# An LSTM inside a mixture-of-experts layer: gates, cell and state turned round for all of its steps

## The chip, the cores and the metric

The kernel runs on one core of a Trainium2 chip. Its time is the device time of one execution, in microseconds (us): the median of three runs of the kernel before is 828.65 us (828.17 to 831.1). The engines of the core run their own instruction streams and wait for each other by semaphores: PE (TensorE) multiplies matrices and transposes, ACT (ScalarE) applies functions, DVE (VectorE) does elementwise work and reductions, POOL (GpSimd) issues the gathers and scatters by index, SP (SyncE) issues the other transfers.

## The reference, cut to what matters

Four layers follow each other on an input of 32 steps x 128 rows x 128 columns. The change touches the end of the first layer and the start of the second. The first is a mixture of eight experts: each row goes through its two best experts. The second begins with an LSTM over the 32 steps, whose input at step t is what the first layer made of step t:

```
x = x + L0_ffn(L0_cond(x))             # two of eight experts for each row
# L1_cond, the LSTM, over t = 0 .. 31:
a = x[t] @ Wx + b + h @ Wh             # 128 x 512
i, f, o = sigmoid of columns 0:128, 128:256, 256:384;  g = tanh of columns 384:512
c = f * c + i * g
h = o * tanh(c)                        # 128 x 128, the output of step t
x = x + L1_ffn(all h)                  # input and weights quantised; the input's scale is its largest value
```

The quantised layer needs the largest |h| of all 32 steps before it can begin, so nothing of it overlaps the LSTM. Its weights (128 x 1152 in all) are quantised in the kernel in blocks of 32 columns and turned for use.

## The kernel before, in words

The first layer's work is cut into three chunks of 8, 12 and 12 steps. Each chunk's rows are sorted by expert into tiles of 128 rows: 23, 31 and 31 tiles, 85 in all. One loop over slots n does the tiles on all engines, software-pipelined: in slot n PE multiplies tile n by the expert's first matrix (`up0`, two banks of three matmuls of 352 columns), turns the hidden values of tile n-1 (`turn_h0`, line 569) and multiplies those of tile n-2 by the second matrix (`down0`); ACT and DVE carry the values between (`silu`, `hidden0`, `high_h0`, `low_h0`, `keep_y`, `add_y`). Each engine does its share in the order in which the loop's body names it.

A matmul that must be accurate is made of three in the fp32r type: high by high, low by high, high by low. A matmul in plain fp32 is recorded as two instructions.

When a chunk's tiles are done, POOL gathers its rows back by index, two gathers a step, part by part (`SPLIT` lists the parts of each chunk in steps), and DVE adds them up (`combine`); PE turns a part (`turn_x1`, line 548) and the LSTM can take its steps. The 8 steps of chunk 0 are put into every other slot of chunk 1's tiles, the 12 of chunk 1 into those of chunk 2's. The 12 steps of the last chunk (20 to 31) come after all tiles, in a stretch of its own, the tail.

The two places do a step differently. Among the tiles (`lstm_inputs`, `lstm_state`) a bank holds rows by 512 gate columns: the bias comes in by a matmul with ones (line 594), the input by three matmuls of 512 columns (lines 515 to 517), the state by one fp32 matmul of 512 columns (line 601). One ACT instruction makes all four gates (line 1008). Three DVE instructions make the cell, ACT its tanh (line 1014), DVE the state as rows (`state`, line 1499), PE turns that state (`turn_state`, line 605) into the free end of one of the `up0` banks, and DVE copies it (`keep_state`, line 1505) to `hT`, where the next step's matmul and the quantised layer read it. Because that bank's end is used, the second half of `up0` waits for the copy. In the tail everything is turned: weights are the stationary operand, gates lie as columns by rows, each gate is four (two-step) blocks of 128 columns (lines 649 to 651 and 657), ACT makes one gate an instruction with its bias as a column (line 1040), and DVE writes the state straight to `hT` (line 1566). Between the two, the cell is turned once (line 663) and copied (line 1576).

In the tail PE has nothing to do for much of the time and multiplies weights for no use (`keep_awake`, line 638: 36 such matmuls while the first rows come, 2 after each step). The quantised weights `l1_q` are made on DVE between the last four steps (lines 1586 to 1595); after the last step PE turns them, ACT and DVE make their high and low parts (lines 1051 and 1603). Then comes the maximum (`whole_max`, line 1613) and the quantised layer.

Of the kernel before, what the change touches and what calls it, by code (L numbers as in the profile page):

```python
# [5 lines left out]
F32 = mybir.dt.float32  # L6
# [37 lines left out]
SPLIT = [[2, 2, 4], [2, 2, 4, 4], [2, 2, 2, 2, 4]]  # L44
# [11 lines left out]
TAIL_PARTS = {s: p for p, (c, s, n) in enumerate(PARTS) if s not in SLOT_OF}  # L56
SLOTS = max(NTT, max(STEP_AT)) + 2
# [70 lines left out]
def mixer_kernel(nc, x, params, consts, wx, bl, w_up, w_down, l1w, w1, w2, out):  # L128
    ctx = ExitStack()
    with ctx:  # L130
# [7 lines left out]
        def layer(parts):  # L138
# [26 lines left out]
        xs_hi, xs_lo, wx_hi, wx_lo, bl2, ones_r = layer([  # L165
            ("xs_hi", [P, 2, N], F32R), ("xs_lo", [P, 2, N], F32R), ("wx_hi", [P, N], F32R),
            ("wx_lo", [P, N], F32R), ("bl2", [33, N], F32R), ("ones_r", [33, P], F32R)])
        oq_hi, oq_lo, _ = [keep(n, s, d) for n, s, d in [
            ("oq_hi", [P, 3, N], F32R), ("oq_lo", [P, 3, N], F32R), ("lstm_rest", [P, 640], F32)]]
        state2 = keep("state2", [P, P])  # L170
        cell_t = state2
# [32 lines left out]
        def gate_at(s, g, steps_in=1):  # L204
# [25 lines left out]
        (gate_s, sig_s, l1_hi, l1_lo) = [  # L230
            layer1.enter_context(nc.sbuf_tensor(n, s, d)) for n, s, d in [
                ("gate_s", [P, NB * 3 * N], F32), ("sig_s", [P, 2, 3 * N], F32),
                ("l1_hi", [P, 9, P], F32R), ("l1_lo", [P, 9, P], F32R)]]
# [43 lines left out]
        (bl_zeroed, wx_scaled, wx_hi_done, wx_lo_done, h_turned, slot_done,  # L277
         state2_done) = map(sem, [
             "bl_zeroed", "wx_scaled", "wx_hi_done", "wx_lo_done", "h_turned",
             "slot_done", "state2_done"])  # L280
# [84 lines left out]
        def turned_state(s):  # L365

            return GV[2 * (SLOT_OF[s] % 2) + 1 if s in SLOT_OF else 3][:, 3 * P:]

# [3 lines left out]
        def _(sp):  # L372
# [30 lines left out]
            sp.wait_ge(bl_zeroed, 1)  # L403
            sp.dma_start(gact[0:1].rearrange("p g d -> p (g d)"), bl).then_inc(wx_in, 16)
            sp.dma_start(gact[32:33].rearrange("p g d -> p (g d)"), bl).then_inc(wx_in, 16)
# [65 lines left out]
        def _(pe):  # L471
# [79 lines left out]
            def up0(n):  # L551
# [35 lines left out]
            def lstm_inputs(s):  # L587
# [15 lines left out]
            def turn_state(s):  # L603
                pe.wait_ge(state2_done, s + 1)
                pe.transpose(turned_state(s), state2[:], ident).then_inc(h_turned, 1)
# [4 lines left out]
            for n in range(SLOTS):  # L610
# [10 lines left out]
                if n == SLOT_OF[0] - 1:  # L621
                    pe.wait_ge(wx_lo_done, 2)
# [9 lines left out]
                if n - 1 in STEP_AT:  # L632
                    turn_state(STEP_AT[n - 1])
# [28 lines left out]
            pe.wait_ge(cell_done, TAIL[0] + 1)  # L662
            pe.transpose(XT[:, 0:P], cell[:], ident).then_inc(h_turned, 1)
# [3 lines left out]
            for s in TAIL:  # L667
# [5 lines left out]
                if s < S - 1:  # L673
                    keep_awake(2)
                else:

                    pe.wait_ge(l1q_done, 1)
                    for n in range(9):
                        last = pe.transpose(GV[n // 4][:, n % 4 * P:(n % 4 + 1) * P],
                                            l1_q[:, n * P:(n + 1) * P], ident)  # L680
                    last.then_inc(l1T_mm, 1)
# [219 lines left out]
        def _(act):  # L901
# [59 lines left out]
            nc.scalar.copy(ones_r[:], cst("ones")[0:33, :])  # L961

            def lstm_weights():
                act.wait_ge(wx_scaled, 2)
                nc.scalar.copy(wx_hi[:], xacc[:]).then_inc(wx_hi_done, 1)
                nc.scalar.copy(bl2[:], gact[0:33].rearrange("p g d -> p (g d)")).then_inc(wx_hi_done, 1)
# [39 lines left out]
            def gates(s):  # L1006
                act.wait_ge(z_mm, s + 1)
                nc.scalar.activation(gact[:].rearrange("p g d -> p (g d)"), Z[:, :], ACT.Tanh,
                                     scale=0.5).then_inc(gates_done, 1)

            def cell_tanh(s):
                act.wait_ge(cell_done, s + 2)
                at = cell_t if s in TAIL else cell
                nc.scalar.activation(tcell[:], at[:], ACT.Tanh, scale=0.5).then_inc(tcell_done, 1)

            high_rows(0)
            for n in range(SLOTS):
# [8 lines left out]
                if n in STEP_AT:  # L1026
                    gates(STEP_AT[n])
# [4 lines left out]
                if 1 <= n <= NTT:  # L1032
                    high_h0(n - 1)
                if 2 <= n < NTT + 2:
# [7 lines left out]

            high_x1(TAIL_PARTS[TAIL[0]])
# [5 lines left out]
            act.wait_ge(l1T_mm, 1)  # L1049
            for b in range(3):  # L1050
                nc.scalar.copy(l1_hi[:, 4 * b:min(4 * b + 4, 9), :].rearrange("p n d -> p (n d)"),
                               GV[b][:, 0:min(4, 9 - 4 * b) * P]).then_inc(l1_hi_done, 1)
# [213 lines left out]
        def _(dve):  # L1266
# [5 lines left out]
            dve.memset(gact[0:33], 0.0).then_inc(bl_zeroed, 1)  # L1272
# [151 lines left out]
            def lstm_parts():  # L1424
# [3 lines left out]
                dve.wait_ge(wx_in, 48)  # L1428
                dve.tensor_scalar(xacc[:, 3 * P:], xacc[:, 3 * P:], 2.0, None, ALU.mult).then_inc(wx_scaled, 1)
                dve.tensor_scalar(gact[0:33, 3, :], gact[0:33, 3, :], 2.0, None, ALU.mult).then_inc(wx_scaled, 1)  # L1430

            def low_lstm():
                dve.wait_ge(wx_hi_done, 2)
                dve.tensor_tensor(wx_lo[:], xacc[:], wx_hi[:].bitcast(F32), ALU.subtract).then_inc(wx_lo_done, 1)
                dve.tensor_tensor(bl2[32:33], gact[32:33].rearrange("p g d -> p (g d)"), bl2[32:33].bitcast(F32),
                                  ALU.subtract).then_inc(wx_lo_done, 1)
# [59 lines left out]
            def state(s):  # L1496

                dve.wait_ge(tcell_done, s + 1)
                dve.scalar_tensor_tensor(out=state2[:], in0=gact[:, 2, :], scalar=1.0, in1=tcell[:],
                                         op0=ALU.add, op1=ALU.mult).then_inc(state2_done, 1)  # L1500

            def keep_state(s):

                dve.wait_ge(h_turned, s + 1)
                dve.tensor_copy(hT[:, block_of(s + 1, P)], turned_state(s)).then_inc(slot_done, 1)
# [6 lines left out]
            for n in range(SLOTS):  # L1512
# [20 lines left out]
                if 1 <= n <= NTT:  # L1533
                    low_h0(n - 1)
                if n in STEP_AT:
                    state_parts(STEP_AT[n])
                if n - 1 in STEP_AT:
                    keep_state(STEP_AT[n - 1])
                if 2 <= n < NTT + 2:
                    add_y(n - 2)  # L1540
# [6 lines left out]
            def step_t(s):  # L1547
# [9 lines left out]
                dve.scalar_tensor_tensor(out=uv[:, 1, :], in0=gact[:, 1, :], scalar=1.0, in1=cell_t[:],  # L1557
# [5 lines left out]
                dve.scalar_tensor_tensor(out=cell_t[:], in0=uv[:, 1, :], scalar=0.5, in1=uv[:, 0, :],  # L1563
# [8 lines left out]
                if s + 2 in TAIL_PARTS:  # L1572
                    low_x1(TAIL_PARTS[s + 2])

            dve.wait_ge(h_turned, TAIL[0] + 1)
            link(dve, dve.tensor_copy(cell_t[:], XT[:, 0:P]))
            combine(TAIL_PARTS[TAIL[0]], 0)
            combine(TAIL_PARTS[TAIL[0]], 1)
            low_x1(TAIL_PARTS[TAIL[0]])
# [494 lines left out]
```

## Time and profile before

| | |
|---|---|
| median of three runs | 828.65 us |
| the profiled execution's own time, and its span | 827.88 us, 826.1 us |
| PE busy, weight loads (PEld) busy | 584.3 us (71%), 476.6 us (58%) |
| DVE busy, ACT busy, POOL busy | 579.5 us (70%), 459.4 us (56%), 265.0 us (32%) |
| mean granted TensorE clock | 0.878 of full |
| gathers of this layer (line 1972) | 64, 61.1 us of POOL |

The span runs from the first to the last instruction of the profiled execution; 1.8 us of its time lie around it. In a timeline row the first number is the start in us from the span's start, the second the length in us, then come engine, line, operation, what it writes and reads, and in brackets how long the engine had been idle and what ended that. PE's rows overlap, since a matmul begins before the one ahead of it has drained: how fast PE goes is read from start to start.

### The profile page before, as it was taken

What the parts mean: (1) busy time and instruction counts of PE and PEld (TensorE: products, weight loads), DVE (VectorE), ACT (ScalarE), POOL (GpSimd) and SP (SyncE); (2) the same over time, 40 slices, a digit from 0 to 9 for tenths busy, and PEclk for the clock granted to TensorE, in tenths of its full rate; (3) what the DMA queues carried; (4) which work ended last, traced back from release to release, by engine and by line L of the source; (5) the groups of instructions that cost most, each with busy time, mean ns of one, the idle gap of its engine ahead of it and who ended that gap; (6) DMA issues with size and microseconds to landing.
All of it is one profiled execution on the core that took longest, in us unless ns stands there. A gap on an engine that the chain in (4) does not pass through costs nothing.

```text
span 826.1 us, 12385 instructions
## 1 busy us (share of the span) xinstructions
PE 584.3 (71%) x3344; PEld 476.6 (58%) x3344; DVE 579.5 (70%) x1397; ACT 459.4 (56%) x1000; POOL 265.0 (32%) x269
## 2 busy tenths in 40 slices
PE   6559999999999987669700005675664879999860
PEld 6458987779877766457500003454443668777650
DVE  6789776757666745567989895887844767677762
ACT  4646665556554434448698647786332456566540
POOL 0777752000720017100000000221377730077274
PEclk9999999999999999879955556998775989999995
DMA  9939542112321012000000004000012222245351
GB/s 337 353 106 319 166 109 59 45 31 73 102 54 44 20 55 52 17 0 1 0 0 0 0 0 152 1 1 0 19 52 89 89 81 78 77 127 159 91 137 61
DMA packets 67249, 65.21 MB, mean 79 GB/s; under 512 B 8306, under 2 KB 56946, under 8 KB 67188
## 3 DMA queue, kind: packets, MB, share of 16 engines
q1 hardware_dynamic: 58996, 47.52, 18.5%
q0 software_dynamic: 8192, 16.92, 7.2%
q8 instruction: 32, 0.52, 0.3%
q14 instruction: 29, 0.24, 0.1%
HBM read 31.34 MB, written 33.07 MB: 78 GB/s over the span
## 4 chain that ended last, share of the span: by engine, by line
PE 43%; DVE 20%; ACT 14%; POOL 10%; issue 9%; DMA 4%; POOLq 0%; DVEq 0%; SPq 0%; ACTq 0%
PE bank L581 4%; POOL xrows L1993 4%; PE bank L560 3%; PE bank L569 3%; ACT gate_s L1085 3%; PE bank L875 3%; POOL hrow L1972 3%; ACT gate_s L1097 3%; PE bank L561 3%; PE bank L562 3%; PE bank L515 3%; PE bank L601 2%; POOL xrows L1958 2%; PE bank L516 2%; PE bank L517 2%
## 5 line engine op out<-in xcount | busy, mean ns | idle before, releaser
L1972 POOL DMA_INDIRECT hrow<-yrows,idx x64 | 61.1, 955 | 167.2 <-DMA yrows<-ysb 148.6
L2006 POOL DMA_INDIRECT hsrow<-yrows,idx x64 | 60.8, 950 | 85.9 <-DMA yrows<-ysb 66.6
L1958 POOL DMA_INDIRECT xrows<-hrow,idx x64 | 66.1, 1034 | 40.7 <-DVE idx L1336 21.5
L581 PE MATMUL bank<-wall,hT_hi 128*128 (+1 forms) x255 | 77.7, 339 | 1.1 <-DVE wall L1301 0.6
L2012 POOL TENSOR_TENSOR wall<-wall_raw,wall 128x512 fp32r<-128x512 f32 x8 | 10.0, 1274 | 211.2 <-ACT wall L1170 211.2
L1993 POOL DMA_INDIRECT xrows<-hsrow,idx x64 | 61.8, 965 | 47.7 <-DVE idx L1336 28.5
L875 PE MATMUL bank<-wall,hT_hi 128*128 x170 | 61.1, 360 | 13.3 <-DVE hT_lo L1879 9.0
L1455 DVE SCALAR_TENSOR_TENSOR h<-bank,xg,silu 128x352 f32<-128x352 f32 x85 | 49.5, 582 | 20.6 <-ACT silu L992 11.0
L690 PE MATMUL bank<-con,tiny 128*1 128x128 f32 x5 | 1.8, 352 | 86.5 <-DVE tiny L1613 86.5
L560 PE MATMUL bank<-wall,xg_hi 128*128 x170 | 59.4, 349 | 1.8 <-DVE xg_lo L1441 1.8
L992 ACT ACTIVATE silu<-bank,xg 128x352 f32<-128x352 f32 x85 | 47.3, 556 | 22.4 <-PE bank L562 21.8
L1874 DVE TENSOR_TENSOR h<-bank,gelu 128x256 f32<-128x256 f32 x85 | 36.0, 423 | 31.9 <-ACT gelu L1238 29.8
L561 PE MATMUL bank<-wall,xg_lo 128*128 x170 | 55.6, 327 | 0.0
L562 PE MATMUL bank<-wall,xg_hi 128*128 x170 | 55.5, 326 | 0.0
L1461 DVE TENSOR_TENSOR hT_lo<-bank,hT_hi 128x384 fp32r<-128x384 f32 x85 | 47.0, 553 | 11.3 <-ACT hT_hi L998 9.8
L1238 ACT ACTIVATE gelu<-bank 128x256 f32<-128x256 f32 x85 | 32.6, 384 | 37.3 <-PE bank L855 36.8
L690 PEld LDWEIGHTS bank<-con,tiny 128*1 128x1 f32 x5 | 0.4, 79 | 87.4 <-DVE tiny L1613 87.4
L581 PEld LDWEIGHTS bank<-wall,hT_hi 128*128 128x128 f32 (+1 forms) x255 | 48.2, 189 | 3.1 <-issue 1.9
L998 ACT CAST hT_hi<-bank 128x384 fp32r<-128x384 f32 x85 | 40.4, 475 | 14.4 <-PE bank L569 14.1
L569 PE MATMUL bank<-con,h 128*128 128x128 f32 x255 | 42.6, 276 | 7.4 <-DVE hT_lo L1461 6.1
L875 PEld LDWEIGHTS bank<-wall,hT_hi 128*128 128x128 f32 x170 | 33.0, 194 | 20.8 <-issue 20.7
L1004 ACT COPY ysb<-bank 128x128 f32<-128x128 f32 x85 | 22.8, 269 | 35.3 <-PE bank L581 34.7
(332 smaller groups left out, 1954.8 us busy)
## 6 DMA issues: line engine op xcount, KB each, us to landing
yrows<-ysb SPq DMA_DIRECT2D x170, 64.0 KB
xrows<-zeros SPq DMA_DIRECT2D x11, 792.0 KB, 9.1
xg<-xrows SPq DMA_DIRECT2D x19, 264.0 KB, 3.5
xg<-xrows SPq DMA_DIRECT2D x19, 256.0 KB, 2.9
wall_raw<-in_w_up SPq DMA_DIRECT2D x8, 352.0 KB, 11.0
tok<-in_x SPq DMA_DIRECT2D x4, 512.0 KB, 9.0
wall_raw<-in_w SPq DMA_DIRECT2D x2, 1024.0 KB, 6.6
out<-orow SPq DMA_DIRECT2D x8, 256.0 KB, 2.2
```

The costliest lines, as they stand in the source:

```text
L560: pe.matmul(to, xg_hi[:, g % 2, at], weights(n, P, first, H0), start=True, stop=False)
L561: pe.matmul(to, xg_lo[:, g % 2, at], weights(n, P, first, H0), start=False, stop=False)
L562: pe.matmul(to, xg_hi[:, g % 2, at], weights(n, P, 2 * H0 + first, H0), start=False, stop=True).then_inc(signal, 1)
L569: last = pe.transpose(HT[:, c * P:(c + 1) * P], h0[:, n % 3, c * P:(c + 1) * P], ident)
L581: last = pe.matmul(y, hT_hi[0:rows, n % 2, at], weights(n, rows, DOWN0 + 2 * P * c, 2 * P), start=(c == 0), stop=(c == 2))
L875: last = pe.matmul(y, hT3_hi[:, n % 2, at], weights3(n, hi, 2 * P), start=(c == 0), stop=(c == 1))
L992: nc.scalar.activation(silu0[:, n % 2, :], GV[2 * (n % 2)][:, 0:H0], ACT.Silu, scale=xg[:, TILES[n][2] % 3, TILES[n][3], P:P + 1]).then_in ...
L1455: dve.scalar_tensor_tensor(out=h0[:, n % 3, 0:H0], in0=GV[2 * (n % 2) + 1][:, 0:H0], scalar=xg[:, TILES[n][2] % 3, TILES[n][3], P:P + 1], ...
L1958: nc.gpsimd.indirect_dma_start(out=xrows[c], out_offset=bass.IndirectOffsetOnAxis(ap=idx[:, k, s:s + 1], axis=0), in_=hrow[:, s, :], in_of ...
L1972: nc.gpsimd.indirect_dma_start(out=yg[:, k, s - STEP0[c], :], out_offset=None, in_=yrows[c], in_offset=bass.IndirectOffsetOnAxis(ap=idx[:, ...
L1993: nc.gpsimd.indirect_dma_start(out=xrows3[c], out_offset=bass.IndirectOffsetOnAxis(ap=idx[:, k, s:s + 1], axis=0), in_=hsrow[:, s, :], in_ ...
L2006: nc.gpsimd.indirect_dma_start(out=yg3[q % 4][:, k, j, :], out_offset=None, in_=yrows3[c], in_offset=bass.IndirectOffsetOnAxis(ap=idx[:, k ...
```

## The change: one layout for all steps, smaller last parts, weights earlier

- Among the tiles the LSTM is done as in the tail. The input takes twelve matmuls of 128 columns (three for each gate), the state four fp32 matmuls of 128 columns; the bias matmul, the turn of the state, its copy and the wait of `up0` go. ACT makes two gates where it made all four, and the other two after `high_h0`. DVE's part of the cell moves behind `add_y`. DVE writes the state to `hT`.
- The bias as a row is loaded, scaled and split no more (two small transfers, some instructions on ACT and DVE early on).
- The cell is no longer turned at the start of the tail. PE starts its 36 idle matmuls after its last tile without waiting for the cell.
- The last chunk's parts are [2, 2, 2, 2, 2, 2] steps, not [2, 2, 2, 2, 4].
- The weights of the quantised layer are quantised before the tail's first `combine`; PE turns them in steps 22, 24 and 26 (`turn_l1`) in place of idle matmuls there and in 23, 25, 27; ACT and DVE split them at the end of steps 22 to 27.

```diff
-SPLIT = [[2, 2, 4], [2, 2, 4, 4], [2, 2, 2, 2, 4]]
+SPLIT = [[2, 2, 4], [2, 2, 4, 4], [2, 2, 2, 2, 2, 2]]
+TURN_L1 = [TAIL[0] + 2, TAIL[0] + 4, TAIL[0] + 6]
...
-                    if signal is v_mm and n - 2 in STEP_AT:
-                        pe.wait_ge(slot_done, STEP_AT[n - 2] + 2)
...
-                pe.matmul(Z[:, :], ones_r[:], bl2[:], start=True, stop=False)
-                product(Z[:, :], xs_hi[:, p % 2, at], xs_lo[:, p % 2, at], wx_hi[:], wx_lo[:],
-                        start=False, stop=False)
+                for g in GATES:
+                    to, hi, lo = Z[:, block_of(g, P)], wx_hi[:, block_of(g, P)], wx_lo[:, block_of(g, P)]
+                    pe.matmul(to, hi, xs_hi[:, p % 2, at], start=(g == GATES[0]), stop=False, skip_group_check=True)
+                    pe.matmul(to, hi, xs_lo[:, p % 2, at], start=False, stop=False, skip_group_check=True)
+                    pe.matmul(to, lo, xs_hi[:, p % 2, at], start=False, stop=False, skip_group_check=True)
...
-                pe.matmul(Z[:, :], hT[:, block_of(s, P)], prm("Wh"), start=False, stop=True).then_inc(z_mm, 1)
+                for g in GATES:
+                    last = pe.matmul(Z[:, block_of(g, P)], prm("Wh")[:, block_of(g, P)], hT[:, block_of(s, P)], start=False,
+                                     stop=(g == GATES[-1]), skip_group_check=True)
+                last.then_inc(z_mm, 1)
...
+            def turn_l1(b):
+
+                pe.wait_ge(l1q_done, 1)
+                need(pe, l1_lo_done, b)
+                for n in range(4 * b, min(4 * b + 4, 9)):
+                    last = pe.transpose(GV[3][:, n % 4 * P:(n % 4 + 1) * P], l1_q[:, n * P:(n + 1) * P], ident)
+                last.then_inc(l1T_mm, 1)
...
-            pe.wait_ge(cell_done, TAIL[0] + 1)
-            pe.transpose(XT[:, 0:P], cell[:], ident).then_inc(h_turned, 1)
+            pe.wait_ge(h0_done, NTT)
             keep_awake(36)
...
-                if s < S - 1:
+                if s in TURN_L1:
+                    turn_l1(TURN_L1.index(s))
+                elif s - 1 not in TURN_L1 and s < S - 1:
+                    if s > TURN_L1[-1]:
+                        pe.wait_ge(l1_lo_done, 3)
                     keep_awake(2)
...
                 if n in STEP_AT:
-                    gates(STEP_AT[n])
+                    gates(STEP_AT[n], GATES[:2])
...
+                if n in STEP_AT:
+                    gates(STEP_AT[n], GATES[2:])
                 if 2 <= n < NTT + 2:
                     keep_y(n - 2)
```

What stands on PE around a step's inputs before: the turns of the hidden values, the bias, the three matmuls of 512 columns, the next `down0`.

```order
L569 MATMUL bank<-con,h 128x128 x3
L594 MATMUL bank<-bl,ones_r 128x512
L515 MATMUL bank<-wx_hi,xs_hi 128x512
L516 MATMUL bank<-wx_lo,xs_hi 128x512
L517 MATMUL bank<-wx_hi,xs_lo 128x512
L581 ISA
L581 MATMUL bank<-wall,hT_hi 128x256
```

And now (the lines have moved: 556 was 569), with the first of the four gates:

```order
L549 MATMUL bank<-wall,xg_hi 128x352
L556 MATMUL bank<-con,h 128x128 x3
L583 MATMUL bank<-xs_hi,wx_hi 128x128
L584 MATMUL bank<-xs_lo,wx_hi 128x128
L585 MATMUL bank<-xs_hi,wx_lo 128x128
```

The last three rows come four times in a row, once for each gate, and then `down0` follows. On ACT, a slot with a step before (1008 the gates, 974 the rows of the next group, 998 `high_h0`, 1004 `keep_y`, 992 `silu`, 1014 the cell's tanh):

```order
L992 ACTIVATE silu<-bank,xg 128x352
L1008 ACTIVATE gact<-bank 128x512
L974 ACTIVATE xg_hi<-bank,par 128x512
L998 CAST hT_hi<-bank 128x384
L1004 COPY ysb<-bank 128x128
L992 ACTIVATE silu<-bank,xg 128x352
L1014 ACTIVATE tcell<-cell 128x128
```

The same slot now:

```order
L980 ACTIVATE silu<-bank,xg 128x352
L997 ACTIVATE gact<-bank,par 128x128 x2
L962 ACTIVATE xg_hi<-bank,par 128x512
L986 CAST hT_hi<-bank 128x384
L997 ACTIVATE gact<-bank,par 128x128 x2
L992 COPY ysb<-bank 128x128
L980 ACTIVATE silu<-bank,xg 128x352
L1004 ACTIVATE tcell<-cell 128x128
```

Half of the gates has moved between `high_h0` and `keep_y`. On DVE, the change from the tiles to the tail before (1508 the last maximum among the tiles, 1576 the cell's copy, 1476 `combine`):

```order
L1499 SCALAR_TENSOR_TENSOR state<-gact,tcell 128x128
L1505 COPY xh<-bank 128x128
L1508 TENSOR_REDUCE maxima<-xh 128x1
L1576 COPY state<-bank 128x128
L1476 SCALAR_TENSOR_TENSOR tok<-hrow,cw,tok 128x128 x4
L1448 TENSOR_TENSOR xs_lo<-bank,xs_hi 128x256
```

And now (1490 the state, 1494 the maximum, 1467 `combine`):

```order
L1490 SCALAR_TENSOR_TENSOR xh<-gact,tcell 128x128
L1494 TENSOR_REDUCE maxima<-xh 128x1
L1571 TENSOR_REDUCE wscale<-sig_s 128x36
L1572 TENSOR_SCALAR wscale<-wscale 128x36
L1573 RECIPROCAL wscale<-wscale 128x36
L1574 TENSOR_TENSOR sig_s<-sig_s,wscale 128x1152
L1575 TENSOR_SCALAR sig_s<-sig_s 128x1152
L1576 TENSOR_TENSOR sig_s<-sig_s,wscale 128x1152
L1467 SCALAR_TENSOR_TENSOR tok<-hrow,cw,tok 128x128 x4
L1439 TENSOR_TENSOR xs_lo<-bank,xs_hi 128x256
```

The six instructions that quantise the weights now stand ahead of the tail's first `combine`; before they stood between its last four steps.

## Rows read from the trace of the kernel before

**Rows 1.** Busy time by window, tiles with steps: PE, PEld, DVE, ACT, POOL, PEclk.

```profile
219.00:303.00 84.00, 80.20 (x453) 61.62 (x452) 53.53 (x156) 41.95 (x103) 11.38 (x12) 1.00 0.16 42
```

**Rows 2.** Timeline, PE in two slots with one step.

```profile
288.41 1.02 PE L601 MATMUL bank<-par,xh 128*128 128x512 f32 x2
...
289.27 0.49 PE L569 MATMUL bank<-con,h 128*128 128x128 f32 x3
...
289.52 0.36 PE L581 MATMUL bank<-wall,hT_hi 128*128 x1
...
291.26 0.49 PE L569 MATMUL bank<-con,h 128*128 128x128 f32 x3
...
291.69 0.50 PE L594 MATMUL bank<-bl,ones_r 33*128 33x512 f32 x1
...
292.92 0.28 PE L581 MATMUL bank<-wall,hT_hi 128*128 x1
...
294.94 1.02 PE L601 MATMUL bank<-par,xh 128*128 128x512 f32 x2
```

**Rows 3.** Timeline, PE: short matmuls of `down0`, 128 columns (584) and 256 (581).

```profile
289.72 0.22 PE L584 MATMUL bank<-wall,hT_lo 128*128 x1
...
289.78 0.34 PE L581 MATMUL bank<-wall,hT_hi 128*128 x1
...
289.95 0.22 PE L584 MATMUL bank<-wall,hT_lo 128*128 x1
```

**Rows 4.** Timeline, ACT: gates in one instruction among the tiles, in four in the tail.

```profile
289.47 0.60 ACT L1008 ACTIVATE gact<-bank 128x512 f32<-128x512 f32 x1 [1.03 <-PE bank L601]
...
316.70 1.29 ACT L1040 ACTIVATE gact<-bank,par 128x128 f32<-128x128 f32 x4 [2.46 <-PE bank L657]
```

**Rows 5.** Timeline, head of the tail on SP, PE and DVE.

```profile
303.92 0.43 SPq L431 DMA_DIRECT2D sig_s<-in_l1w  x1
...
304.25 8.44 PE L638 MATMUL bank<-wx_hi 128*128 128x512 f32 x36
...
311.67 1.40 DVE L1476 SCALAR_TENSOR_TENSOR tok<-hrow,cw,tok 128x128 f32<-128x128 f32 x4 [6.04 <-DMA hrow<-yrows,idx]
...
316.28 1.05 PE L657 MATMUL bank<-xh,par 128*128 128x128 f32 x8
```

**Rows 6.** Transfers: KB, and us from issue to landing.

```profile
sig_s<-in_l1w SPq DMA_DIRECT2D x1, 576.0 KB, 4.0
```

**Rows 7.** Timeline of the tail: its steps (657), the combines (1476), the weights (1586 to 1593).

```profile
325.27 1.16 PE L657 MATMUL bank<-xh,par 128*128 128x128 f32 x8 [0.86 <-DVE xh L1566]
...
328.21 1.16 PE L657 MATMUL bank<-xh,par 128*128 128x128 f32 x8
...
331.50 1.16 PE L657 MATMUL bank<-xh,par 128*128 128x128 f32 x8 [0.49 <-DVE xh L1566]
...
337.15 1.14 DVE L1476 SCALAR_TENSOR_TENSOR tok<-hrow,cw,tok 128x128 f32<-128x128 f32 x4 [5.03 <-DMA hrow<-yrows,idx]
...
339.86 2.08 PE L657 MATMUL bank<-xh,par 128*128 128x128 f32 x8 [5.31 <-DVE xh L1566]
...
347.77 1.34 DVE L1586 TENSOR_REDUCE wscale<-sig_s 128x36 f32<-128x1152 f32 x1
...
351.18 1.35 DVE L1592 TENSOR_TENSOR sig_s<-sig_s,wscale 128x1152 f32<-128x1152 f32 x1
351.31 1.77 PE L657 MATMUL bank<-xh,par 128*128 128x128 f32 x8 [2.50 <-DVE xh L1566]
...
352.56 0.76 DVE L1593 TENSOR_SCALAR sig_s<-sig_s 128x1152 f32<-128x1152 f32 x1
```

**Rows 8.** Busy time by window, tail, as rows 1: the granted clock falls.

```profile
338.00:339.00 1.00, 0.00 (x0) 0.00 (x0) 0.93 (x5) 0.00 (x0) 0.00 (x0) 0.51 0.00 0
```

**Rows 9.** Timeline, DVE: end of the tail.

```profile
361.50 0.69 DVE L1570 TENSOR_REDUCE maxima<-xh 128x1 f32<-128x512 f32 x1
...
363.49 0.15 DVE L1613 TENSOR_REDUCE tiny<-maxima 128x1 f32<-128x8 f32 x1
```

More of the change, by code:

```diff
@@ L125, in need, with mixer_kernel @@
         engine.wait_ge(semaphore, value)
-def mixer_kernel(nc, x, params, consts, wx, bl, w_up, w_down, l1w, w1, w2, out):
+def mixer_kernel(nc, x, params, consts, wx, w_up, w_down, l1w, w1, w2, out):
     ctx = ExitStack()
@@ L1004, in keep_y, with gates @@
                 nc.scalar.copy(ysb[:, n % 4, :], Y[:, 0:P]).then_inc(half_done, 1)
-            def gates(s):
+            def gates(s, some):
                 act.wait_ge(z_mm, s + 1)
-                nc.scalar.activation(gact[:].rearrange("p g d -> p (g d)"), Z[:, :], ACT.Tanh,
-                                     scale=0.5).then_inc(gates_done, 1)
+                for g in some:
+                    last = nc.scalar.activation(gact[:, g, :], Z[:, block_of(g, P)], ACT.Tanh, scale=0.5,
+                                                bias=prm("blT")[:, g:g + 1])
+                if some == GATES[2:]:
+                    last.then_inc(gates_done, 1)
             def cell_tanh(s):
                 act.wait_ge(cell_done, s + 2)
-                at = cell_t if s in TAIL else cell
-                nc.scalar.activation(tcell[:], at[:], ACT.Tanh, scale=0.5).then_inc(tcell_done, 1)
+                nc.scalar.activation(tcell[:], cell[:], ACT.Tanh, scale=0.5).then_inc(tcell_done, 1)
             high_rows(0)
@@ L1048, in _ @@
                     high_x1(TAIL_PARTS[s + 2])
[L1049 to L1052, printed above, removed]
+                if s in TURN_L1:
+                    high_l1(TURN_L1.index(s))
             act.wait_ge(factor_done, 1)
@@ L1534, in _ @@
                     low_h0(n - 1)
+                if 2 <= n < NTT + 2:
+                    add_y(n - 2)
                 if n in STEP_AT:
                     state_parts(STEP_AT[n])
[L1537 to L1540, printed above, removed]
                 if 6 <= n < 6 + NB:
@@ L1556, in step_t @@
                 dve.wait_ge(gate_done, 4 * k + 1)
-                dve.scalar_tensor_tensor(out=uv[:, 1, :], in0=gact[:, 1, :], scalar=1.0, in1=cell_t[:],
+                dve.scalar_tensor_tensor(out=uv[:, 1, :], in0=gact[:, 1, :], scalar=1.0, in1=cell[:],
                                          op0=ALU.add, op1=ALU.mult).then_inc(uv_done, 1)
@@ L1562, in step_t @@
                 dve.wait_ge(uv_done, 2 * s + 2)
-                dve.scalar_tensor_tensor(out=cell_t[:], in0=uv[:, 1, :], scalar=0.5, in1=uv[:, 0, :],
+                dve.scalar_tensor_tensor(out=cell[:], in0=uv[:, 1, :], scalar=0.5, in1=uv[:, 0, :],
                                          op0=ALU.mult, op1=ALU.add).then_inc(cell_done, 1)
@@ L1573, in step_t, with low_l1 @@
                     low_x1(TAIL_PARTS[s + 2])
[L1575 to L1579, printed above, removed]
-            for s in TAIL[:-BS]:
-                step_t(s)
+                if s - 1 in TURN_L1:
+                    low_l1(TURN_L1.index(s - 1))
+            def low_l1(b):
+                dve.wait_ge(l1_hi_done, b + 1)
+                at = slice(4 * b, min(4 * b + 4, 9))
+                dve.tensor_tensor(l1_lo[:, at, :].rearrange("p n d -> p (n d)"), GV[3][:, 0:min(4, 9 - 4 * b) * P],
+                                  l1_hi[:, at, :].rearrange("p n d -> p (n d)").bitcast(F32),
+                                  ALU.subtract).then_inc(l1_lo_done, 1)
             raw = l1_raw.rearrange("p (g k) -> p g k", k=32)
@@ L1588, in _ @@
             link(dve, dve.reciprocal(wscale[:, 1, :], wscale[:, 0, :]))
[L1589 to L1596 removed]
+            link(dve, dve.tensor_tensor(qv, raw, wide(wscale[:, 1, :], 32), ALU.mult))
+            link(dve, dve.tensor_scalar(l1_q, l1_q, MAGIC, MAGIC, ALU.add, ALU.subtract))
+            dve.tensor_tensor(qv, qv, wide(wscale[:, 0, :], 32), ALU.mult).then_inc(l1q_done, 1)
+            combine(TAIL_PARTS[TAIL[0]], 0)
+            combine(TAIL_PARTS[TAIL[0]], 1)
+            low_x1(TAIL_PARTS[TAIL[0]])
+            for s in TAIL:
+                step_t(s)
+                if s == S - 2:
                     link(dve, dve.tensor_scalar(ysT[:], prm("condT"), P ** -0.5, None, ALU.mult))
```

74 lines of the change are left out of this document (17 added, 57 removed).

## Prediction, made before the changed kernel had run

> **What bounds the kernel now.** I read the page first, then the timeline of two slots that hold one LSTM step, then the tail from its first gather to the maximum, and last the granted clock there. Among the tiles PE is the bound: in 219 to 303 us it is busy 80.2 of 84 us, DVE 53.5 and ACT 42.0 [rows 1]. So a step put among the tiles costs what PE spends on it, and the reader is to look at starts, not lengths. In the tail no engine is full. A step there is a ring: state matmuls on PE, four gates on ACT, cell on DVE, tanh, state. From 325.27 to 328.21 it turns once in 2.94 us; the next turn, with a reduction and a combine on DVE in front, takes 3.29 [rows 7]. At 337.15 DVE has waited 5.03 us for gathered rows: the combine of the last, four-step part stands in step 25 and wants all eight of its gathers. PE was idle 5.31 us, the granted clock fell from 1.00 to 0.51 (half, 1.2 GHz) [rows 8], and the block of state matmuls after it took 2.08 us where 1.16 is usual. A second gap, of 2.50 us, ahead of 351.31 (1.77 us) came where DVE worked on the weights between steps [rows 7]. The tail is what the change can shorten.
>
> **Among the tiles, for each of 20 steps.** State: four matmuls of 128 columns in place of one of 512. The same columns pass, so at least nothing is added; the tail's block of four is 1.16 us long against 1.02 for the one [rows 2, 7], so at most 0.14. I take half, +0.07.
> Inputs: from the three turns at 291.26 to `down0` at 292.92 are 1.66 us; without inputs the same stretch takes 0.25 (289.27 to 289.52), so inputs cost 1.41 now, 0.18 of it the wait ahead of line 594 (291.69 − 291.26 − 0.25), which stays [rows 2]. Twelve matmuls of 128 columns, each with its own weights, come instead. The nearest rows are `down0`'s: a pair of 256 and 128 columns goes by in 0.23 us, 289.72 to 289.95 [rows 3], 0.115 for each; twelve are 1.38, with the wait 1.56: +0.15. The lower bound is the 0.06 from a short matmul's start to the next one's: 0.72, or −0.51 a step; the upper is the whole recorded length of one, 0.22: 2.64, or +1.41. I take the middle, since the pair averages weights loaded for every matmul, as here.
> The turned state and the wait for its copy: `down0` and `up0` last 1.74 us in the slot without them (289.52 to 291.26) and 2.02 in the one with them (292.92 to 294.94) [rows 2]: −0.28.
> ACT: two gates in front of `high_h0` where four stood. The tail makes four in 1.29, so two in 0.65, against 0.60 for all four in one [rows 4]: `high_h0` comes 0.05 later and the next slot's turns wait for its low part: +0.05 at most. The other two gates, 0.65, fall between `high_h0` and `keep_y`, where ACT waits for PE's `down0`; ACT, at half its time [rows 1], has room.
> DVE loses the copy; the cell's three instructions run later in the slot, and their next reader, the tanh, is a slot away. Sum: 0.07 + 0.15 − 0.28 + 0.05 = −0.01 a step, nothing over 20; by the bounds, 20 × (−0.51 − 0.28) = −16 to 20 × (0.14 + 1.41 + 0.05) = +32 (the gain of 0.28 not counted there).
> The early edits (two small transfers on SP ahead of loads that wait for scatters anyway, a few bias instructions on ACT and DVE while PE is the bound) I put at nothing; without that cover they are a microsecond.
> The Trainium skill, page TensorE: Matmul & The Clock Gate, section Back-to-back issue gap, gives about 81 ns for a 128-column matmul in a stream that loads weights for each. By it twelve would take 0.97, an estimate, 8 us less over 20 steps than by the pair. Rows 3 differ, 115 ns for a mean of 192 columns, and I let the measured pair decide the sum; the page's way is a rival below.
>
> **Head of the tail.** The first combine starts at 311.67, when its gathers have landed [rows 5]. Now DVE must first quantise: the weights leave at 303.92 and take 4.0 to land [rows 5, 6], 307.9. Then a reduction of 1.34, a multiply of 1.35, a rounding of 0.76, a second multiply like the first [rows 7], 4.8 in all, and 0.7 (estimate) for two short instructions and the links: 313.4. The gathers no longer hide it: +1.7.
> PE's 36 idle matmuls last 8.44 us and started at 304.25, after the cell's turn [rows 5]. They now start right behind the last tile, 1 to 2 us earlier (estimate), and end near 311, while the first rows come at about 315 and the first inputs at 316.5. A gap of 2.50 was enough before to halve the clock [rows 7], so I expect it to be halved here. Twelve input matmuls of 1.4 us then take about 2.4 (2.08 to 1.16 is 1.8 times), +1.0; the first block of state matmuls +0.6, half of a second +0.5: +2.1. The first block starts at 316.28 + 1.7 + 1.0 = 319.0.
>
> **Steps of the tail.** From the waits for rows at 311.67 (4 gathers) and 337.15 (24), a gather takes 25.5 / 20 = 1.27 us. The part of step 28 is there at about 332, that of step 30 at 337. They are wanted after steps 25 and 27, near 338 and 344: no wait, so the 5.03 goes. The weights' instructions between the last steps go too. What is late next is DVE: of the low parts now at the ends of steps 23, 25 and 27 (1.3 us for all three: 361.50 + 0.69 to 363.49, less start-up [rows 9]), 0.6, 0.6 and 0.2. Step 24 has a reduction, a low part and a combine in front: 3.29 + 0.6 = 3.9. Step 26 has a low part in place of the reduction: 3.3. Step 28: 3.29 + 0.2 = 3.5. ACT's two long copies cost 0.15 each. Nine steps at 2.94, these three and 0.3: 37.4 us, and 1.1 for the halved clock: the last state at 357.5. Before, it is there when the last reduction starts, 361.50 [rows 9]: −4.0.
> **End.** The maximum followed that reduction by 1.3 us because the low parts stood between [rows 9]. They are gone: −1.25.
>
> Sum: −4.0 − 1.25 + 0.0 = −5.2. The profiled execution took 827.88 us for a span of 826.1, so 822.7; it lies 0.77 below the median of the runs, 828.65, so the median should be 823.4. The clock at the start of the quantised layer I leave as it is, after a gap as long as before.
>
> **Rivals.** (a) As summed: 823.4, its own range 821 to 826, chance 0.45. (b) The clock holds at the head: the 2.1 go, 821.3. For it: the turns and idle matmuls break up the gap; against it: the 2.50 us. 0.13. (c) Short matmuls follow each other faster than the pair shows, as by the page's rule. By the lower bound 0.66 less on each step, 13 us; DVE, combines and row turns share the slots, so half: 816.8. Against it: weight loads 0.23 apart for two. 0.07. (d) The tail gives it back: in steps 24 and 28 PE idles for 1.5 to 2 us behind DVE, with fewer idle matmuls than before, and the clock falls twice more, 1.8 each: 827.0, no change to be measured. 0.20. (e) Slower: the later cell. The tanh stands on ACT ahead of the next slot's `high_h0`; it now waits for the cell, the cell for `add_y`, that for `keep_y`, that for the second pair of gates. If this ring closes on PE's turns of hidden values, each step pays those gates, 0.65: +13, 836.4. It decides only when `high_h0` slips by more than the state matmuls and `up0` of the next slot, about 2 us; my sum has it slip by 0.7 to 1.0. 0.10. (f) Slower: a 128-column matmul takes its whole 0.22 on PE: +1.26 a step, 25 us, 848.6. Against it: two such rows start 0.23 apart with a longer one between. 0.05.
>
> **How the numbers follow.** A measurement of this kernel can tell about 0.5%, 4.1 us, from no change: faster is below 824.5, slower above 832.8. Faster: 0.31 of (a), all of (b) and (c), 0.03 of (d): 0.54. Slower: (e) with (f), 0.15 less a little for (e)'s milder forms: 0.14. Same: 0.32. The range leaves (e) and (f) out above and the ends of (c) below: 817.5 to 829.5.
>
> **What would show it.** Right: 6.5 to 6.6 us from step to step among the tiles where it was 6.53 (288.41 to 294.94 [rows 2]); inputs 1.5 to 1.6 us on PE; in the tail no DVE wait for rows after the first, steps 24, 26 and 28 at 3.9, 3.3 and 3.5 and the others at 2.94; the first combine right behind the weights, near 313.4; a granted clock of 0.5 there for some microseconds. Wrong: PE waiting for `low_h0` or the gates in every step's slot; matmuls of 128 columns starting 0.2 apart, or 0.06; a wait for rows in step 28; a halved clock after step 24.

## The result, and the profile after

The changed kernel takes 818.41 us (median of four runs, 815.81 to 820.68) where the kernel before takes 828.84 on the same chip: 0.9863 of it, 95% interval 0.9839 to 0.9888. The forecast was 823.4: right in direction and inside its range, but the gain is 10.4 us, double the 5.2 forecast. The profiled execution took 820.68 us, its span is 818.9.

The lead of the changed kernel at four places of the two profiled executions, from starts in the rows:

| stretch | before | after | difference | forecast |
|---|---|---|---|---|
| to the last state matmuls among the tiles | 300.72 | 293.49 | -7.2 | 0 |
| from there to the tail's first state matmuls | 15.56 | 18.62 | +3.1 | +2.7 |
| from there to the last reduction | 45.22 | 38.65 | -6.6 | -6.7 |
| from there to the maximum | 1.99 | 0.72 | -1.3 | -1.25 |
| sum: start of the maximum | 363.49 | 351.48 | -12.0 | -5.25 |

Three terms came out near the forecast, the third partly by luck, as the account below says. The first was put at nothing and is 7.2 us (6.7 when the changed kernel was run again). The last state matmuls among the tiles of the kernel before:

```profile
300.72 1.13 PE L601 MATMUL bank<-par,xh 128*128 128x512 f32 x2 [0.38 <-DVE xh L1505]
```

Where the 7.2 us come from is seen in PE's rows of the changed kernel, two slots with one step (they answer to [rows 2]), and its last state matmuls:

```profile
284.96 0.49 PE L556 MATMUL bank<-con,h 128*128 128x128 f32 x3
285.21 0.31 PE L583 MATMUL bank<-xs_hi,wx_hi 128*128 128x128 f32 x1
...
286.58 0.34 PE L568 MATMUL bank<-wall,hT_hi 128*128 x1
...
288.28 1.05 PE L591 MATMUL bank<-xh,par 128*128 128x128 f32 x8
...
289.17 0.49 PE L556 MATMUL bank<-con,h 128*128 128x128 f32 x3
...
293.49 1.05 PE L591 MATMUL bank<-xh,par 128*128 128x128 f32 x8
```

The inputs begin 0.25 behind the turns (284.96 to 285.21), as `down0` began behind them in a slot without inputs [rows 2], where the bias matmul began 0.43 behind them. From the turns to `down0` are 1.62 us, less 0.25 is 1.37 for twelve matmuls, 0.11 apart; before it was 1.41, and 1.56 was forecast. `down0` and `up0` after them take 1.70 (286.58 to 288.28) where they took 2.02. The state's matmuls take 0.89 (288.28 to 289.17), 0.03 more than before. From step to step it is 6.21 (282.07 to 288.28) where it was 6.53. The steps are not all alike: of the 19 from the first state matmuls among the tiles to the last, most gain about 0.28, three gain 0.66. PE's waits for the low part of the hidden values are 4.1 us in all, 4.2 before. PE is still the bound, as the window shows (it answers to [rows 1]):

```profile
219.00:296.00 77.00, 74.36 (x586) 71.26 (x585) 50.22 (x140) 46.18 (x136) 9.06 (x10) 1.00 0.16 43
```

PE works 74.4 of 77 us. ACT makes two gates ahead of `high_h0` in 0.63, where all four took 0.60 in [rows 4]:

```profile
289.37 0.63 ACT L997 ACTIVATE gact<-bank,par 128x128 f32<-128x128 f32 x2 [0.81 <-PE bank L591]
```

`high_h0` keeps its place, then, to 0.03 us. The head of the tail, all engines on one timeline (it answers to [rows 5]):

```profile
295.32 8.36 PE L624 MATMUL bank<-wx_hi 128*128 128x512 f32 x36
...
296.59 0.43 SPq L420 DMA_DIRECT2D sig_s<-in_l1w  x1
...
300.70 1.35 DVE L1571 TENSOR_REDUCE wscale<-sig_s 128x36 f32<-128x1152 f32 x1 [2.39 <-DMA sig_s<-in_l1w]
...
306.18 1.26 DVE L1467 SCALAR_TENSOR_TENSOR tok<-hrow,cw,tok 128x128 f32<-128x128 f32 x4
...
307.50 0.69 PE L537 MATMUL bank<-con,tok 128*128 128x128 f32 x2 [3.82 <-DVE tok L1467]
...
309.38 0.58 PE L635 MATMUL bank<-xs_hi,wx_hi 128*128 128x256 f32 x1 [1.20 <-DVE xs_lo L1439]
...
312.11 1.91 PE L643 MATMUL bank<-xh,par 128*128 128x128 f32 x8
```

DVE quantises from 300.70 to 306.2, and the first combine comes right behind it, 1.7 later after the last state matmuls among the tiles than before. PE stands still for 3.82 us; the clock falls, the inputs take 2.73 (309.38 to 312.11) and the first block 1.91. The granted clock in two windows, at the head and in step 27 (it answers to [rows 8]):

```profile
308.00:310.00 2.00, 0.81 (x4) 0.62 (x4) 0.42 (x1) 0.65 (x2) 1.39 (x3) 0.50 0.18 45
...
335.00:338.00 3.00, 3.00 (x16) 3.00 (x16) 1.12 (x4) 1.57 (x5) 0.00 (x0) 0.51 0.02 5
```

PE's rows of the steps in the tail, and DVE's at its end (they answer to [rows 7, 9]):

```profile
324.63 1.16 PE L643 MATMUL bank<-xh,par 128*128 128x128 f32 x8 [0.35 <-DVE xh L1550]
...
328.52 1.16 PE L643 MATMUL bank<-xh,par 128*128 128x128 f32 x8 [0.52 <-DVE xh L1550]
...
331.46 1.16 PE L643 MATMUL bank<-xh,par 128*128 128x128 f32 x8 [0.35 <-DVE xh L1550]
...
334.63 2.08 PE L643 MATMUL bank<-xh,par 128*128 128x128 f32 x8 [0.85 <-DVE xh L1550]
...
338.58 1.06 PE L643 MATMUL bank<-xh,par 128*128 128x128 f32 x8
...
341.97 1.16 PE L643 MATMUL bank<-xh,par 128*128 128x128 f32 x8 [0.50 <-DVE xh L1550]
```

```profile
350.76 0.69 DVE L1554 TENSOR_REDUCE maxima<-xh 128x1 f32<-128x512 f32 x1
...
351.48 0.16 DVE L1592 TENSOR_REDUCE tiny<-maxima 128x1 f32<-128x8 f32 x1
```

Step 24 takes 3.89 (forecast 3.9), step 26 3.17 (3.3), step 28 3.39 (3.5). No combine after the second waits for rows. In step 27 the clock falls once more, and that step takes 3.95, 1.0 more than a plain one. The maximum follows the last reduction at once.

From 351.48 to the end, 467.4 us pass, and 462.6 did in the profiled execution before, so of the 12.0 only 7.2 are left in this pair. It is one execution of each: 827.88 lies below all four times of the kernel before, 820.68 is the longest of the changed kernel's four. The experiments below show how much of this is the change.

### The profile page after: what moved, and what is told of

The parts are those of the page before. It is cut to its first block, busy times and chain, and to the rows that moved or that the text cites. A ratio compares the mean times of both kernels' runs of the same rounds, so it can differ in the third digit from the quotient of the medians.

```text
span 818.9 us, 12915 instructions
## 1 busy us (share of the span) xinstructions
PE 582.1 (71%) x3591; PEld 501.1 (61%) x3591; DVE 575.5 (70%) x1374; ACT 469.3 (57%) x1060; POOL 267.0 (33%) x269
## 4 chain that ended last, share of the span: by engine, by line
PE 44%; DVE 21%; ACT 15%; issue 7%; POOL 7%; DMA 5%; SPq 0%; POOLq 0%; DVEq 0%; ACTq 0%
PE bank L568 4%; POOL xrows L1972 4%; PE bank L556 3%; ACT gate_s L1080 3%; DMA xg<-xrows 3%; ACT gate_s L1092 3%; PE bank L547 3%; PE bank L549 3%; PE bank L548 3%; PE bank L865 3%; PE bank L591 2%; POOL xrows L1937 2%; PE bank L504 2%; PE bank L845 1%; PE bank L843 1%
## 5 line engine op out<-in xcount | busy, mean ns | idle before, releaser
L1951 POOL DMA_INDIRECT hrow<-yrows,idx x64 | 62.9, 982 | 159.6 <-DMA yrows<-ysb 141.0
L1853 DVE TENSOR_TENSOR h<-bank,gelu 128x256 f32<-128x256 f32 x85 | 36.0, 423 | 33.6 <-ACT gelu L1233 29.5
L547 PE MATMUL bank<-wall,xg_hi 128*128 x170 | 55.9, 329 | 1.8 <-DVE xg_lo L1432 1.8
L549 PE MATMUL bank<-wall,xg_hi 128*128 x170 | 55.5, 327 | 0.0
```

The costliest lines, as they stand in the source:

```text
L1951: nc.gpsimd.indirect_dma_start(out=yg[:, k, s - STEP0[c], :], out_offset=None, in_=yrows[c], in_offset=bass.IndirectOffsetOnAxis(ap=idx[:, ...
```

## The experiments

**The cause of the 7.2 us.** Theory A: the gaps around the bias matmul of 33 rows belong to a matmul that uses fewer rows than the array. Rival B: the gap ahead is a wait that stays, as the prediction had it. Three kernels tell them apart. The first is the kernel before with zeros added to the bias matmul:

```diff
-            ("wx_lo", [P, N], F32R), ("bl2", [33, N], F32R), ("ones_r", [33, P], F32R)])
+            ("wx_lo", [P, N], F32R), ("bl2", [P, N], F32R), ("ones_r", [P, P], F32R)])
...
-            nc.scalar.copy(ones_r[:], cst("ones")[0:33, :])
+            nc.scalar.copy(ones_r[:], cst("ones"))
...
```

> The kernel before, with its bias matmul over 128 rows in place of 33 (the rows added hold zeros; the result is the same). Theory A: the gaps ahead of and behind the bias matmul (starts 0.43 apart from the turns of hidden values, 0.43 to the next input matmul and 0.34 behind that, where full matmuls of 512 columns start 0.23 apart) belong to a matmul of fewer rows than the array. They go: 0.4 to 0.5 us less on each of 20 steps, 8 to 10 us, 819 to 821. Rival B, as the prediction had it: the gap ahead is a wait for the gates that stays whatever the matmul's rows: at most the gap behind goes, and if that too is a wait or a weight load, nothing: 825 to 829.

Measured: 824.25 us, 0.9921 of before (0.9901 to 0.9941), where the kernel before took 830.76 beside it: 6.5 less. That is below the 8 to 10 of theory A and above what rival B allows, so the time alone does not decide; the rows do. PE's rows before, from behind the bias matmul on:

```profile
292.12 0.50 PE L515 MATMUL bank<-wx_hi,xs_hi 128*128 128x512 f32 x1
292.46 0.40 PE L516 MATMUL bank<-wx_lo,xs_hi 128*128 128x512 f32 x1
292.69 0.39 PE L517 MATMUL bank<-wx_hi,xs_lo 128*128 128x512 f32 x1
```

and the same stretch with 128 rows:

```profile
286.55 0.49 PE L569 MATMUL bank<-con,h 128*128 128x128 f32 x3
286.80 0.48 PE L594 MATMUL bank<-bl,ones_r 128*128 128x512 f32 x1
287.12 0.40 PE L515 MATMUL bank<-wx_hi,xs_hi 128*128 128x512 f32 x1
...
287.81 0.28 PE L581 MATMUL bank<-wall,hT_hi 128*128 x1
```

With [rows 2], the starts before are 0.43, 0.43, 0.34, 0.23, 0.23 apart from the turns to `down0`, and 0.25, 0.32, 0.23, 0.23, 0.23 with zeros in the rows: 1.66 and 1.26. The same number of columns passes with 0.40 less. The gap of 0.18 ahead goes with the short rows: it is no wait. B is out. The 0.40 is not won in every step: from the first state matmuls among the tiles to the last are 6.3 us less, 0.37 to 0.43 in 16 of the 19 steps and nothing in three. There PE waits for DVE at the turn of the state, before and with zeros:

```profile
243.11 0.33 PE L605 MATMUL bank<-con,state 128*128 128x128 f32 x1 [0.17 <-DVE state L1499]
```

```profile
240.39 0.33 PE L605 MATMUL bank<-con,state 128*128 128x128 f32 x1 [0.56 <-DVE state L1499]
```

The time won goes into this wait. The change takes the turn out, and its three steps with 0.66 are these.

Two kernels measure it by itself: the changed one with one more matmul ahead of each step's inputs, of 33 rows or (with `wx_hi[:, ...]`) of 128.

```diff
+                pe.matmul(Z[:, :], wx_hi[0:33, 0:P], wx_hi[0:33, :], start=True, stop=False, skip_group_check=True)
                 for g in GATES:
```

> The changed kernel with one more matmul of 33 rows and 512 columns ahead of each of the 20 steps' inputs (its product is overwritten by the first input matmul). Theory A: it costs its 0.23 and the gaps of a short-row matmul, 0.6 to 0.7 on each step, 12 to 14 us: 830 to 832. Rival B: it costs its columns, 0.23, 4.6 us: 823.

> The changed kernel with one more matmul of 128 rows and 512 columns in the same place (its product is overwritten). Both theories: 0.21 to 0.25 on each of 20 steps, 4 to 5 us: 823. Under theory A it is 7 to 9 us faster than the one with 33 rows, under rival B the same.

Measured side by side: 832.73 us with 33 rows, 1.0026 of before (1.001 to 1.0041), and 824.92 with 128, 0.9936 (0.9919 to 0.9953): 7.8 apart, as expected, 0.39 a step. PE's rows with 33 rows, from the turns:

```profile
289.48 0.52 PE L556 MATMUL bank<-con,h 128*128 128x128 f32 x3
289.93 0.50 PE L581 MATMUL bank<-wx_hi 33*128 33x512 f32 x1
290.36 0.33 PE L584 MATMUL bank<-xs_hi,wx_hi 128*128 128x128 f32 x1
290.52 0.28 PE L585 MATMUL bank<-xs_lo,wx_hi 128*128 128x128 f32 x1
```

and with 128:

```profile
288.71 0.49 PE L556 MATMUL bank<-con,h 128*128 128x128 f32 x3
288.96 0.49 PE L581 MATMUL bank<-wx_hi 128*128 128x512 f32 x1
...
289.34 0.28 PE L585 MATMUL bank<-xs_lo,wx_hi 128*128 128x128 f32 x1
```

From the turns to the second input matmul are 1.04 and 0.63. A is shown from both sides: 0.40 a step taken away, 0.39 to 0.41 put back.

**The two halves of the change.** The transposed gates, cell and state alone, with the old parts and the weights quantised and turned at the end:

```diff
-SPLIT = [[2, 2, 4], [2, 2, 4, 4], [2, 2, 2, 2, 2, 2]]
+SPLIT = [[2, 2, 4], [2, 2, 4, 4], [2, 2, 2, 2, 4]]
...
```

> The transposed gates, cell and state among the tiles alone: the last chunk again in parts of 2, 2, 2, 2, 4 steps and the quantised weights again made in the last four steps, as before. Theory A: the tiles gain 7 us (0.33 to 0.36 on each of 20 steps), the tail keeps its waits: 821 to 822, and the other half of the change is worth 3 to 4 us. Rival, the prediction's sum: nothing from the tiles, 828, and 5 from the tail in the changed kernel; the other 5 would then have to be found after the maximum.

Measured: 823.21 us, 0.9911 (0.9894 to 0.9928), 7.5 less than the 830.76 beside it. Its rows on DVE, a combine and the maximum:

```profile
329.52 1.14 DVE L1459 SCALAR_TENSOR_TENSOR tok<-hrow,cw,tok 128x128 f32<-128x128 f32 x4 [3.71 <-DMA hrow<-yrows,idx]
...
356.23 0.15 DVE L1587 TENSOR_REDUCE tiny<-maxima 128x1 f32<-128x8 f32 x1
```

The maximum is 7.3 earlier than before, the wait for eight gathers is still there, and the other half then brings 4.7 more (356.23 to 351.48). So the tail's terms add up as forecast, and the whole of the surprise lies in the tiles. From the first state matmuls there to the last the new layout brings 6.8 and the zeros in the bias matmul alone 6.3. The layout's gain is a sum: 0.40 a step for the short matmul that goes, 0.36 lost by twelve input matmuls in place of three long ones and the bias (1.37 for 1.01 with zeros), 0.32 for the turned state.

**What is lost behind the maximum.** The changed kernel was run again, and with it three that take away what the prediction charged to the head and to the steps.

> The changed kernel itself, for comparison on this chip: 0.986 of the kernel before. It also tells whether the 4.8 us that its first profile lost behind the maximum of the states were of that execution: if so, the lead at the maximum, near 12 us, is kept to the end within 2 us; if they are a cost of the change, 4 to 5 us are lost there again.

Measured: 817.99 us, 0.9864 (0.984 to 0.9889). Its maximum starts at 351.6, the rest takes 464.7. In all thirteen profiles the rest takes 462.6 to 467.4; the kernel before is the shortest, and the kernel with zeros in the bias matmul, which has nothing edited behind the tiles, needs 465.9. So 3.3 us of the loss are seen without the change; the medians, 10.4 and 11.5 us below before, carry the 12.0 better than that one pair does. A small part is the change's: the first product of the quantised layer starts 4.37 behind the maximum in both its profiles and 4.06 in the kernel before, and the granted clock between the two is 0.51 and 0.73. The prediction had left this clock as it was.

> The changed kernel with 52 idle matmuls in place of 36 at the head of the tail, so that PE works until the first rows are there. Theory: the granted clock then holds at 1.00, the first step's inputs take 1.5 in place of 2.7 us and the first block of state matmuls 1.2 in place of 1.9: 2 us less than the changed kernel. Rival: the clock falls for another reason (or the inputs wait for something else): no change beyond 0.5 us.

The edit is `keep_awake(52)` for `keep_awake(36)`. Measured: 817.45 us, 0.9853 (0.983 to 0.9876). The clock holds:

```profile
308.00:310.00 2.00, 0.81 (x7) 0.70 (x7) 0.42 (x1) 0.65 (x2) 1.45 (x2) 1.00 0.25 62
```

The first block starts 15.3 behind the first idle matmul (16.8 and 16.5 in the two profiles of the changed kernel), the second 3.24 behind the first and not 3.69: 1.6 to 1.9 us, near the 2.1 forecast for the halved clock. Step 27 keeps its clock as well, and the maximum comes at 348.8, 2.7 earlier. The time itself shows 0.5, less than the runs can tell, as the rival had it; whether the rest is given back later stays open.

> The changed kernel with the layer's weights loaded early, into two tiles that are free by then, and quantised among the expert tiles, in ten instructions of DVE over ten slots without a step; their turns stay in the tail. Theory: the first combine then starts when its gathers land, near 9 us behind the last tile's down0 as in the kernel before and not 10.9 behind it, gathers take 0.95 us each again, PE's idle gap is short enough or the clock falls for less: 2 to 4 us less than the changed kernel. Rival: what the quantising cost is hidden anyway, or DVE's ten instructions push the tiles back by as much: within 1 us.

```diff
-            sp.dma_start(l1_raw, l1w).then_inc(l1w_in, 16)
...
+                if n == 30:
+                    sp.wait_ge(wx_lo_done, 1)
+                    sp.dma_start(l1_five[:], l1w[:, 0:5 * P]).then_inc(l1w_in, 16)
+                    sp.dma_start(xacc[:], l1w[:, 5 * P:9 * P]).then_inc(l1w_in, 16)
...
+                if 50 <= n < 60:
+                    quantise(n - 50)
```

Measured: 814.95 us, 0.9829 (0.9801 to 0.9856), 3.0 less than the changed kernel beside it. The head on one timeline:

```profile
302.88 0.94 POOL L1970 DMA_INDIRECT hrow<-yrows,idx  x1 [0.30 <-issue]
...
304.20 1.26 DVE L1473 SCALAR_TENSOR_TENSOR tok<-hrow,cw,tok 128x128 f32<-128x128 f32 x4 [6.00 <-DMA hrow<-yrows,idx]
```

The combine waits for gathers again and starts 9.0 behind PE's first idle matmul, where it was 10.9. The tiles lose nothing by DVE's ten instructions: their last state matmuls start at 293.4, as in the changed kernel (293.5), and the maximum comes at 347.5. The forecast term (+1.7 for the quantising) is confirmed at 1.9.

> As the kernel with weights quantised among the tiles, and their turns with high and low parts at the head of the tail, while the first rows are gathered; two idle matmuls then stand in every step of the tail. Theory: steps 24, 26 and 28 lose the low parts (0.6, 0.6 and 0.2 us) and step 27 its halved clock (1.0): 2 to 2.5 us less again, 4 to 6 less than the changed kernel. Rival: the low parts lie beside waits of DVE and the steps stay as long: within 0.5 us of the kernel with the turns in the tail.

```diff
+            turn_l1()
+            pe.wait_ge(l1_lo_done, 1)
+            keep_awake(30)
+            pe.wait_ge(l1_lo_done, 3)
...
+                if s < S - 1:
+                    keep_awake(2)
```

Measured: 815.61 us, 0.9832 (0.9809 to 0.9856): no gain over the last. PE's rows at the head:

```profile
299.49 8.68 PE L630 MATMUL bank<-wx_hi 128*128 128x512 f32 x30 [1.97 <-DVE l_lo L1590]
...
308.01 0.38 PE L543 MATMUL bank<-con,tok 128*128 128x128 f32 x2
...
311.12 1.05 PE L649 MATMUL bank<-xh,par 128*128 128x128 f32 x8
```

The steps did shorten: from the first block to the last are 32.9 us (to 344.05), 34.8 in the kernel before it. But the idle matmuls waited for the low part, ran at half clock at first, and lasted past the first rows, which were there 2 us before 308.01. Theory right for the steps; the expectation failed at the head. Into other banks the turns need no such wait:

> Weights quantised among the tiles and turned at the head of the tail, as before, but into four other banks, with 38 idle matmuls that wait for nothing. Theory: the idle matmuls of the last form ran at half clock past the first rows (299.5 to 308.2, rows at 306.0); now they end near 305.5, the first block of state matmuls starts near 308.5 as in the kernel with the turns in the tail, and the steps keep the 32.9 us from first to last block: 2 us less than either, 812 to 813 where the kernel before is 829. Rival: rows come no earlier than that and the clock falls at the head as well: 814 to 815.

Measured: 814.96 us, 0.9823 (0.9806 to 0.9839). The first block is at 309.44, the last at 343.04, 33.6 behind it and not 32.9, the maximum at 346.7, 0.9 earlier than with the turns in the tail; the time is the same. The 2 us expected were not found: the time is the rival's, though the clock held at the head, and why the first block is not nearer 308.5 stays open.

**The clock behind the maximum.** The changed kernel with idle matmuls there:

```diff
+                if n == 1:
+                    keep_awake(11)
                 pe.wait_ge(max_col, n)
...
+                if n == 1:
+                    keep_awake(2)
                 pe.wait_ge(max_row, n)
...
-            pe.wait_ge(l1_lo_done, 3)
+            keep_awake(11)
             up_gate(0, 0)
```

> The changed kernel with idle matmuls while the maximum of the states is taken and the factors are made: 11 behind the last step, 2 and 11 between. Theory: the granted clock is at half from 351 to 356 or later only because PE stood still there; with PE at work the first block of the quantised layer's products runs at 1.00, the three products of a bank at 0.21 apart and not 0.43: 3 to 4 us less. Rival: that stage is bound by the copies on ACT and the maxima on DVE, which a faster PE only waits for: within 1 us.

Measured: 815.65 us, 0.9822 (0.9803 to 0.9841), against 0.9864 (0.984 to 0.9889) for the changed kernel, measured at another time on another chip. The granted clock there, in the changed kernel:

```profile
356.00:362.00 6.00, 6.00 (x15) 4.69 (x16) 1.82 (x8) 1.16 (x1) 0.00 (x0) 0.51 0.00 0
```

and with the idle matmuls:

```profile
348.00:356.00 8.00, 7.80 (x37) 5.70 (x36) 5.00 (x15) 4.55 (x9) 0.00 (x0) 1.00 0.00 0
```

From the first product of the quantised layer to its last maximum are 124.3 us where 126.1 and 127.0 stood in the changed kernel, and that product starts 0.37 sooner after the maximum: 2.1 to 3.1, most of what was expected for this stage. It does not reach the end of the profiled execution: from that last maximum on are 338.6 us, where 336.1 and 334.3 stood, so the rest behind the maximum takes 466.9, as long as in the changed kernel. This execution was the longest of its five (819.82). How much of the better median belongs to the clock stays open.

> Both: weights turned early with 38 idle matmuls, and idle matmuls at the maximum. Theory: the sum of the two, 809 to 811. Rival: the stage behind the maximum gives its part back, as in the kernel with the idle matmuls alone: 812 to 814.

Measured: 812.61 us (809.65 to 816.92), 0.9796 (0.9772 to 0.9821), the lowest median of all; its maximum starts at 345.3. The sum of the two, 809 to 811, was not reached: the time is in the rival's range, and the rest behind the maximum takes 465.9, no less than the 465.8 with the early turns alone. It beats the kernel before by 17 us, and its interval lies below that of the changed kernel. The granted clock holds from the last tile into the quantised layer:

```profile
296.00:356.00 60.00, 49.92 (x293) 39.63 (x291) 32.63 (x106) 28.79 (x85) 22.74 (x24) 1.00 0.11 28
```

## Why the prediction came out at half the gain

- **Inputs among the tiles: the step that failed.** The prediction took "0.18 of it the wait ahead of line 594, which stays". The other part, 0.115 for each short matmul, was right: 1.38 forecast for twelve, 1.37 measured. But the 0.18 is no wait. It is the gap ahead of a matmul of 33 rows between matmuls of 128, and goes with it: -0.04 a step where +0.15 was forecast, 3.8 us over 20 steps. The sign was in the rows: nothing is named as ending that idle time, and the next two gaps, 0.43 and 0.34, are as odd beside 0.23. What the runs put in the place of the wait is the 0.40 that a matmul of 33 rows costs around itself, taken away and put back.
- **Why short rows cost this** is not shown. The Trainium skill has a rule that would explain it, in TensorEngine Tiling (Array Packing), section Tiling Modes, Key Properties: changing the array's tiling mode drains the engine. The trace agrees as far as it shows rows: 0.40 a step for one matmul of 33 rows. The mode itself is in no row here.
- **The smaller terms of the tiles** were each taken on the safe side: the state +0.03 and not +0.07, the turned state -0.32 and not -0.28, ACT nothing and not +0.05. That is 0.13 a step, 2.6 us. With the inputs it makes -0.33 for -0.01; the first and last state matmuls say -0.36 on the mean, in part since three steps win 0.66 where PE had waited at the turn of the state, a wait that no term held.
- **Head of the tail:** right, +3.1 for +2.7: 1.7 for the quantising, as forecast, and 1.3 for the inputs at half clock where 1.0 was forecast. Both parts were taken away one by one.
- **Steps:** 24, 26 and 28 are right to 0.15 us each, and so is the end. That the whole stretch fits to 0.1 is luck: step 27 lost 1.0 to the clock, which the sum did not hold, and against it stand 0.35 less in the first step (3.69 for 2.94 + 1.1), 0.25 less in those three, and the 0.3 for ACT's copies, which no row shows.
- **Rival (c),** short matmuls 0.06 apart, named a time (816.8) near the result, but not its cause: they start 0.11 apart, as the pair in [rows 3] said.
- **Rival (d),** the clock falling in steps 24 and 28: it fell in one step in each profile of the changed kernel (27, and 25 when run again), for about 1 us, and in one of the five other profiles with the same steps. It was given 0.20 as a loss of 3.6.
- **Rivals (e) and (f),** slower: PE's waits for the low part of the hidden values did not grow (4.1 us for 4.2), and no input matmul takes 0.22 from start to start.

## What to carry to other kernels

Read PE's pace from start to start and ask of every gap that nothing is named for: here a matmul of 33 rows among those of 128 cost more in gaps than in columns, and zeros in the missing rows took the gaps away. When a stall is counted as staying, say what it waits for; if no row says it, bound it from zero. When the parts of a sum miss by more than the sum does, its fit is luck. A lead at a landmark and a lead in the time are two measurements: compare the stretch behind it over several executions before charging it to the change.

## What the runs showed of the hardware that was not expected

A matmul of 96 rows among those of 128 shows no such gap; between 33 and 96 nothing was measured. In `down0` of the changed kernel the one of 96 starts 0.06 behind the last of 128, and the next of 128 0.17 behind the last of 96:

```profile
286.98 0.22 PE L571 MATMUL bank<-wall,hT_lo 128*128 x1
287.04 0.27 PE L567 MATMUL bank<-wall,hT_lo 96*128 x1
287.15 0.33 PE L568 MATMUL bank<-wall,hT_hi 96*128 x1
287.32 0.32 PE L547 MATMUL bank<-wall,xg_hi 128*128 x1
```

Gathers grow while DVE quantises. POOL's rows of the changed kernel:

```profile
301.75 0.95 POOL L1951 DMA_INDIRECT hrow<-yrows,idx  x1 [0.31 <-issue]
303.00 2.00 POOL L1951 DMA_INDIRECT hrow<-yrows,idx  x1 [0.30 <-issue]
305.30 1.79 POOL L1951 DMA_INDIRECT hrow<-yrows,idx  x1 [0.30 <-issue]
```

The two of 2.00 and 1.79 stand beside the two multiplies and the rounding (302.72 to 306.27); beside the reduction ahead of them a gather takes its 0.95, and with the weights made among the tiles the ones at the head take 0.94. The Trainium skill, SBUF — State Buffer, section SBUF: two separate sides, says of a DMA issued from POOL that its descriptors cannot be written while DVE holds the ports that the two share. The runs agree in the lengthening; which of the three instructions holds it they don't tell.
